# Q, K and V by three one-pass products of rounded parts instead of one fp32 product

## The chip, the cores and the metric

One core of a Trainium2 chip runs the whole program. The metric is the device time of one execution in microseconds; the median of the runs is compared.

## The reference

A language-model layer on 32 sequences of 512 tokens with 256 channels: an embedding gather, a two-way Mamba block with a residual, then an attention and mixture-of-experts block. Attention runs over the leading axis of the [32, 512, 256] activations, so each of the 512 batch columns is a causal sequence of 32 steps. The part that the change touches is the first projection (shortened):

```python
ln1 = _layer_norm(hidden_states, ln1_weight, ln1_bias)
qkv = jnp.einsum('sbh,oh->sbo', ln1, qkv_weight)      # 256 -> 384: 16 query, 4 key, 4 value heads of 16
scores = jnp.einsum('bgqsd,bgtd->bgqst', qb, kb) * scale
attn = jax.nn.softmax(jnp.where(causal, scores, min), axis=-1)
h1 = hidden_states + einsum(attn @ vb, proj_weight)
logits = layer_norm(h1) @ router_weight               # top 2 of 8 experts, then the expert products
```

All inputs and outputs are fp32.

## The kernel before

Three stages run one after the other: Mamba (64 turns), attention with routing (32 chunks), experts. A short routing stage stands between the last two. The change is in `attention_stage`.

A chunk `c` is 16 batch columns, 512 rows of 256 channels. Five engines run programs of their own, written out by hand in slots, one slot per chunk, and tied by counting semaphores.

TensorE's slot `c`: `scores(c)` (L1395), `turn_v(c)` (transposes of the values, L1385), `qk(c+1)` (the Q/K/V product of the next chunk, L1376), `turn2(c-1)` (transposes of the second norm's rows, L1445), `ranks(c-2)`, `router(c-1)` (L1454), `turn_p(c)` (transposes of the probabilities, L1405), `products(c)` (L1424), `project(c)` (L1433), `turn1(c+2)` (transposes of the normalised rows, L1366).

ScalarE's slot: exponentials of the four score banks (L1279), copies of the queries (L1259), keys (L1267) and values (L1274) out of PSUM, copies of the second norm's transposes (`x2t`, L1303), of the probabilities (L1286) and of the attention outputs (L1297), and at its end `lt_copy(c+2)` (L1251), which applies the norm's weight and bias to two transposed blocks of [128, 512] and leaves them in `lt`.

VectorE's slot: `add_projection(c-1)` (L1570), `stats2(c-1)` (L1576, L1580), `less_max(c)` in two halves (row maximum L1542, subtraction L1545), `v_copy(c)` (L1533), `normalise2(c-1)` (L1590), `sums(c)` (L1552, L1555), `keep_logits(c-1)` (L1597), `place(c-2)`, `stats1(c+2)`, `first_input`, `pick_experts(c-1)` and `normalise(c+2)` (L1525).

GpSimd's slot: `scales2(c-1)` (L1192, L1194), `base(c-1)` (L1209), `normalise(c)` of the probabilities (L1203), `scales1(c+2)` (L1183 to L1187), and from chunk 2 on `send(c-2)`, eight indirect transfers of rows to the experts' input (L1216). SyncE loads rows four chunks ahead and stores results.

`qk` makes three groups of [128, 512] (two of queries, one of keys and values), each of two fp32 products; the page shows each product as two records. The Mamba and expert stages already form some products from three one-pass products of rounded parts: `PARTS = ((0, 0), (0, 1), (1, 0))` names the pairs of part (0) and rest (1).

Of the kernel before, what the change touches and what calls it, by code (L numbers as in the profile page):

```python
# [17 lines left out]
F32 = mybir.dt.float32  # L18
F32R = mybir.dt.float32r
# [3 lines left out]
ALU = mybir.AluOpType  # L23
ACT = mybir.ActivationFunctionType
AX_X = mybir.AxisListType.X

P = 128
DM = 256
KD = DM // P
# [9 lines left out]
SEQ = 512  # L39
# [9 lines left out]
PARTS = ((0, 0), (0, 1), (1, 0))  # L49
# [909 lines left out]
NCH = 32  # L959
# [7 lines left out]
QT = 3  # L967
# [17 lines left out]
def attention_stage(nc, w, h1_dram, out, xd_dram, both_all):  # L985
# [8 lines left out]
    with ctx:  # L994
        def sb(name, shape, dt=F32):
            return ctx.enter_context(nc.sbuf_tensor(name, shape, dt))

        wq = sb("a_wq", [P, KD, QT, P])
        wp = sb("a_wp", [P, 2, DM])
        wr = sb("a_wr", [P, KD, NE])  # L1000
        lnw = sb("a_lnw", [P, 2, KD])
        lnb = sb("a_lnb", [P, 2, KD])
# [12 lines left out]
        r1 = sb("a_r1", [P, NCH * TT])  # L1015
        core = sb("a_core", [P, TT, DM])
        lt = sb("a_lt", [P, KD, SEQ])
        qt = sb("a_qt", [GD + S_A, BB, NQ, S_A])
        kb = sb("a_kb", [GD + S_A, BB, NG, S_A])
        vs = sb("a_vs", [P, BB, NG, S_A])  # L1020
# [38 lines left out]
        A = [ctx.enter_context(nc.psum_tensor(f"a_pa{i}", [P, SEQ], F32)) for i in range(4)]  # L1059
        B = [ctx.enter_context(nc.psum_tensor(f"a_pb{i}", [P, SEQ], F32)) for i in range(4)]  # L1060

        names = """c0 ld_w ld_h0 ld_h1 ld_h2 ld_h3 st1 rq1 core_ok t1_ps lt_ok qk_ps qk_ok v_ps v_ok s_ps mx_ok
          sub_ok ex_ok su_ok rc_ok p_ok pt_ps pt_ok av_ps ao_ok pr_ps fi_ok hh_ok bs_ok st2 ve2 rr2 x2_ok t2_ps x2t_ok
          lg_ps lg_ok st_b rt rk_ps od_ok scat""".split()
        S = {n: ctx.enter_context(nc.semaphore("a_" + n)) for n in names}
        block = ctx.enter_context(nc.Block())

        def wait_apart(eng, *waits):


            waits = [(s, v if isinstance(v, int) else eng.to_reg(v)) for s, v in waits]
            eng.wait_ge(S["c0"], 1)
            for semaphore, value in waits:
                if not (isinstance(value, int) and value <= 0):
                    eng.wait_ge(semaphore, value)

        def after(eng, name, value):

            if not (isinstance(value, int) and value <= 0):
                eng.wait_ge(S[name], value)  # L1080
# [164 lines left out]
        def _(act):  # L1245
            act.wait_ge(S["ld_w"], 16 * 5)

            def lt_copy(c):
                for k in range(KD):
                    act.wait_ge(S["t1_ps"], KD * c + k + 1)  # L1250
                    act.activation(lt[:, k, :], B[k][:], ACT.Identity, bias=lnb[:, 0, k:k + 1],  # L1251
                                   scale=lnw[:, 0, k:k + 1]).then_inc(S["lt_ok"], 1)

            def q_copy(c, q):

                act.wait_ge(S["qk_ps"], QT * c + q // 2 + 1)
                after(act, "s_ps", 4 * c)
                rows = slice(GD * (q % 2), GD * (q % 2 + 1))
                act.activation(qt[0:GD, :, q, :], B[q // 2][rows, :].rearrange("p (b s) -> p b s", b=BB), ACT.Copy  # L1259
                               ).then_inc(S["qk_ok"], 1)  # L1260
# [90 lines left out]
        def _(pe):  # L1351
            mm = nc.tensor.matmul
# [6 lines left out]
            def turn1(c):  # L1359
                pe.wait_ge(S["core_ok"], TT * (c + 1))  # L1360
                for k in range(KD):
                    if k == 0:
                        after(pe, "ao_ok", 8 * (c - 1))
                        after(pe, "qk_ok", QK * c)
                    for j in range(TT):
                        i = nc.tensor.transpose(B[k][:, j * P:(j + 1) * P], core[:, j, k * P:(k + 1) * P], ident[:])  # L1366
                    i.then_inc(S["t1_ps"], 1)

            def qk(c):

                pe.wait_ge(S["lt_ok"], KD * (c + 1))
                for t in range(QT):
                    if t == 2:
                        after(pe, "v_ok", 2 * c - 1)
                    for k in range(KD):
                        i = mm(B[t][:], wq[:, k, t, :], lt[:, k, :], start=(k == 0), stop=(k == KD - 1))  # L1376
                    i.then_inc(S["qk_ps"], 1)

            def turn_v(c):
# [89 lines left out]
                n.then_inc(S["rk_ps"], 1)  # L1469

            turn1(0)
            qk(0)
            turn1(1)

# [29 lines left out]
        def _(dve):  # L1504
            tt, ts, stt = nc.vector.tensor_tensor, nc.vector.tensor_scalar, nc.vector.scalar_tensor_tensor

            def stats1(c):
                dve.wait_ge(S[f"ld_h{c % RING}"], 16 * TT * (c // RING + 1))
                for j in range(TT):
                    i = nc.vector.bn_stats(stats[:, j, :], h1[c % RING][:, j, :])  # L1510
                i.then_inc(S["st1"], 1)
                wait_apart(dve, (S["st1"], 2 * c + 1))
                for j in range(TT):
                    i = nc.vector.bn_aggr(mv[:, j, :], stats[:, j, :])
                i.then_inc(S["st1"], 1)
# [12 lines left out]
            def v_copy(c):  # L1528

                for i in range(2):  # L1530
                    dve.wait_ge(S["v_ps"], 2 * c + i + 1)
                    after(dve, "av_ps", 4 * c)
                    tt(vb[:, 8 * i:8 * i + 8, :], B[V_BANK[i]][:].rearrange("p (b n) -> p b n", b=8),  # L1533
                       vmask[:].unsqueeze(1).to_broadcast([P, 8, NG * HD]), ALU.mult).then_inc(S["v_ok"], 1)

            def less_max(c, banks):

                for n in banks:
                    i = BANKS[n]
                    each = A[i][:].rearrange("p (b g t) -> p b g t", b=4, g=NG)  # L1540
                    dve.wait_ge(S["s_ps"], 4 * c + n + 1)
                    nc.vector.tensor_reduce(mx[:, 4 * i:4 * i + 4, :], each, AX_X, ALU.max).then_inc(S["mx_ok"], 1)  # L1542
                    dve.wait_ge(S["mx_ok"], 4 * c + n + 1)
                    after(dve, "pt_ps", 4 * c)
                    tt(ss[:, 4 * i:4 * i + 4], each,  # L1545
                       mx[:, 4 * i:4 * i + 4, :].unsqueeze(3).to_broadcast([P, 4, NG, S_A]), ALU.subtract
                       ).then_inc(S["sub_ok"], 1)
# [16 lines left out]
            def add_projection(c):  # L1564

                for n, i in enumerate((1, 0)):
                    dve.wait_ge(S["pr_ps"], 2 * c + n + 1)
                    dve.wait_ge(S["fi_ok"], TT * (c + 1))
                    after(dve, "bs_ok", c)
                    tt(hh[:, 2 * i:2 * i + 2, :], A[i][:].rearrange("p (j e) -> p j e", j=2),  # L1570
                       fi[:, 2 * i:2 * i + 2, :], ALU.add).then_inc(S["hh_ok"], 1)

            def stats2(c):
                for n, j in enumerate(BANKS):
                    dve.wait_ge(S["hh_ok"], 2 * c + n // 2 + 1)
                    i = nc.vector.bn_stats(st2[:, j, :], hh[:, j, :])  # L1576
                i.then_inc(S["st2"], 1)
                wait_apart(dve, (S["st2"], 2 * c + 1))
                for j in range(TT):
                    i = nc.vector.bn_aggr(mv2[:, j, :], st2[:, j, :])  # L1580
                i.then_inc(S["st2"], 1)
# [11 lines left out]
            def keep_logits(c):  # L1593
                dve.wait_ge(S["lg_ps"], c + 1)
                if not (isinstance(c, int) and c == 0):
                    dve.wait_ge(S["rt"], ROUTES * (c - 1) + PICKS)
                nc.vector.tensor_copy(lgc[:], B[3][:, 0:TT * NE].rearrange("p (j e) -> p j e", j=TT)  # L1597
                                      ).then_inc(S["lg_ok"], 1)
# [41 lines left out]
            def place(c, p):  # L1640
# [22 lines left out]
                tt(xs[p][:, :, AHEAD], first[:], xs[p][:, :, SECOND], ALU.subtract).then_inc(S["rt"], 1)  # L1663
                dve.wait_ge(S["rt"], at + 13)

            dve.wait_ge(S["c0"], TABLES)
            stats1(0)
            normalise(0)
# [3 lines left out]
            def slot(c, p):  # L1672
                first = isinstance(c, int) and c == 0
                if not first:
                    add_projection(c - 1)
                    stats2(c - 1)
                less_max(c, (0, 1))
                v_copy(c)
                if not first:
                    normalise2(c - 1, 1 - p)  # L1680
                less_max(c, (2, 3))
                sums(c)
                if not first:
                    keep_logits(c - 1)
                    if not (isinstance(c, int) and c < 2):
                        next_rows(c - 2)
                        place(c - 2, p)
                if c + 2 < NCH:
                    stats1(c + 2)
                first_input(c)  # L1690
                if not first:
                    pick_experts(c - 1)
                if c + 2 < NCH:
                    normalise(c + 2)

            slot(0, 0)
            slot(1, 1)
            for h in range(1, NCH // 2):
# [546 lines left out]
```

## Time and profile before

| what | us |
|---|---|
| median of 3 runs (lowest, highest) | 4533.55 (4532.99, 4534.39) |
| the profiled execution: its time, its span | 4532.11, 4530.2 |
| TensorE busy in the span | 4033.6 (89%) |
| VectorE, ScalarE, GpSimd busy | 3692.3, 2838.2, 2383.6 |
| mean granted clock of TensorE | 0.891 |

Busy times overlap, so a share says how full an engine is, not what sets the end. A matmul's start is recorded and its end is modelled. In the rows of the next section "idle before" is followed by what ended the idle time; "remote" marks a release that the profile can't name. The attention stage runs from about 2524 to 3510 us. The granted clock of 1 is 2.4 GHz, 0.5 is 1.2 GHz.

### The profile page before, as it was taken

What the parts mean: (1) busy time and instruction counts of PE and PEld (TensorE: products, weight loads), DVE (VectorE), ACT (ScalarE), POOL (GpSimd) and SP (SyncE); (2) the same over time, 40 slices, a digit from 0 to 9 for tenths busy, and PEclk for the clock granted to TensorE, in tenths of its full rate; (3) what the DMA queues carried; (4) which work ended last, traced back from release to release, by engine and by line L of the source; (5) the groups of instructions that cost most, each with busy time, mean ns of one, the idle gap of its engine ahead of it and who ended that gap; (6) DMA issues with size and microseconds to landing.
All of it is one profiled execution on the core that took longest, in us unless ns stands there. A gap on an engine that the chain in (4) does not pass through costs nothing. (4 is left out here: it accounts for less than half of the span.)

```text
span 4530.2 us, 69815 instructions
## 1 busy us (share of the span) xinstructions
PE 4033.6 (89%) x19212; PEld 2998.7 (66%) x19213; DVE 3692.3 (82%) x6988; ACT 2838.2 (63%) x4714; POOL 2383.6 (53%) x1989
## 2 busy tenths in 40 slices
PE   6999999999999999999999599898998199989998
PEld 4666666666666666666666477776777188878987
DVE  7999999999999999999999477777777266666666
ACT  5777777777777777777777455555555044444444
POOL 3545555555455555555454455556555455565555
PEclk8989898889898889888989788889888599999999
DMA  2212222212222222222222212222221255555555
GB/s 66 46 41 50 41 50 41 50 41 50 41 49 42 47 43 46 44 46 45 45 45 41 48 66 68 73 68 72 70 71 62 96 87 92 90 91 90 85 90 82
DMA packets 197950, 272.58 MB, mean 60 GB/s; under 512 B 23378, under 2 KB 142547, under 8 KB 197843
## 3 DMA queue, kind: packets, MB, share of 16 engines
q0 software_dynamic: 94720, 131.65, 16.6%
q1 hardware_dynamic: 99680, 137.43, 10.8%
q10 hardware_dynamic: 3442, 2.21, 0.2%
q8 instruction: 50, 0.82, 0.1%
q14 instruction: 58, 0.47, 0.0%
HBM read 121.07 MB, written 150.14 MB: 60 GB/s over the span
## 5 line engine op out<-in xcount | busy, mean ns | idle before, releaser
L608 PE MATMUL pj<-xt,win 128*128 128x512 f32 x3144 | 918.5, 451 | 13.7 <-DVE uc L793 10.5
L608 PEld LDWEIGHTS pj<-xt,win 128*128 128x128 f32 x3144 | 674.6, 217 | 200.1 <-issue 46.9
L2002 POOL DMA_INDIRECT out<-e_y,e_to x272 | 456.9, 1680 | 377.2 <-ACT e_y L2095 310.8
L300 POOL TENSOR_TENSOR r<-r,neg_half 128x4 f32<-128x4 f32 x64 | 91.0, 1422 | 842.7 <-ACT r L383 842.7
L793 DVE SCALAR_TENSOR_TENSOR uc<-pj,convw,uc 128x511 f32<-128x511 f32 (+2 forms) x780 | 516.8, 728 | 4.8 <-ACT uc L407 4.8
L656 PE MATMUL po<-yz,wout 128*128 128x512 f32 x1024 | 485.3, 630 | 28.2 <-ACT fb L486 28.2
L2052 PE MATMUL e_p<-e_w,e_a 128*128 128x256 f32 x3264 | 422.6, 288 | 48.4 <-DVE e_a L2150 48.4
L325 POOL TENSOR_TENSOR wk<-v,uc 128x512 f32<-128x512 f32 x260 | 333.5, 1283 | 246.3 <-DVE v L841 245.5
L2052 PEld LDWEIGHTS e_p<-e_w,e_a 128*128 128x128 f32 x3264 | 399.9, 194 | 59.0 <-DVE e_a L2150 53.4
L656 PEld LDWEIGHTS po<-yz,wout 128*128 128x128 f32 x1024 | 199.3, 199 | 311.5 <-issue 309.6
L2040 PE MATMUL e_p<-e_xt,e_w 128*128 128x512 f32 x1632 | 389.8, 395 | 6.0 <-DVE e_xt L2142 6.0
L2148 DVE CAST e_a<-e_af 128x512 fp32r<-128x512 f32 x272 | 165.7, 609 | 269.1 <-ACT e_af L2088 134.7
L2040 PEld LDWEIGHTS e_p<-e_xt,e_w 128*128 128x128 f32 x1632 | 304.2, 189 | 70.0 <-issue 6.4
L329 POOL TENSOR_TENSOR tp<-wk,bb 128x512 f32<-128x512 f32 x260 | 333.2, 1282 | 30.5 <-POOL wk L325 19.9
L677 PE MATMUL po<-wfus,fo 128*128 128x256 f32 x1024 | 238.1, 386 | 75.2 <-ACT fo L477 75.2
L1216 POOL DMA_INDIRECT expert_in<-a_xs,a_idx x256 | 250.3, 978 | 98.0 <-issue 79.6
L2095 ACT ACTIVATE e_y<-e_p,e_share 128x256 f32<-128x256 f32 x272 | 114.4, 472 | 295.1 <-PE e_p L2052 180.2
L848 DVE TENSOR_TENSOR_SCAN tp<-y,tp 128x512 f32<-128x512 f32 x256 | 291.7, 1198 | 0.0
L677 PEld LDWEIGHTS po<-wfus,fo 128*128 128x128 f32 x1024 | 189.3, 190 | 151.4 <-ACT fo L477 128.2
L2088 ACT ACTIVATE e_af<-e_p 128x512 f32<-128x512 f32 x272 | 162.9, 599 | 200.0 <-PE e_p L2040 198.3
L833 DVE SCALAR_TENSOR_TENSOR wk<-wk,lg 128x1024 f32<-128x1024 f32 x130 | 229.5, 1765 | 70.7 <-ACT lg L463 70.7
L415 ACT ACTIVATE zs<-pj 128x512 f32<-128x512 f32 x260 | 155.7, 599 | 168.9 <-PE pj L608 168.9
(246 smaller groups left out, 9193.1 us busy)
## 6 DMA issues: line engine op xcount, KB each, us to landing
e_x<-expert_in SPq DMA_DIRECT2D x138, 260.0 KB
bb<-bc SPq DMA_DIRECT2D x65, 512.0 KB, 5.4
h_rows<-fb POOLq DMA_DIRECT2D x64, 512.0 KB, 6.4
h_rows<-h0c SPq DMA_DIRECT2D x32, 512.0 KB
a_h<-h_rows SPq DMA_DIRECT2D x128, 128.0 KB
out<-a_bs SPq DMA_DIRECT2D x128, 128.0 KB
bc<-xd SPq DMA_DIRECT2D x65, 128.0 KB
e_w1s<-in_moe_w POOLq DMA_DIRECT2D x10, 512.0 KB, 4.2
```

The source lines that it names most:

```text
L325: pool.tensor_tensor(wk[:, m, :], v[:, m, :], uc[d][:, m, :], ALU.mult).then_inc(S["dtu_ok"], 1)
L329: pool.tensor_tensor(tp[:, m, :], wk[:, m, :], bb[d][:, 0, :], ALU.mult).then_inc(S["tp_ok"], 1)
L608: i = mm(pj[m][:], win[d][wp][:, k, c:c + P], xt[xp][:, k, :], start=(k == 0 and n == 0), stop=(k == KD - 1 and n == 2))
L656: i = mm(po[k][:], wout[d][:, m, k * P:(k + 1) * P], yz[:, m, :], start=(m == 0), stop=(m == MD - 1))
L677: i = mm(po[h][:, jj * DM:(jj + 1) * DM], fo[:, k, j * P:(j + 1) * P], wfus[d][:, k, :], start=(k == 0), stop=(k == KD - 1))
L793: stt(uc[d][:, m, to], pj[m][:, of], convw[d][:, m, tap:tap + 1], uc[d][:, m, to], ALU.mult, ALU.add).then_inc(S["cv"], 1)
L833: stt(wk[:, mm, :], wk[:, mm, :], 1.0, lg[:, mm, :], ALU.subtract, ALU.subtract).then_inc(S["g_ok"], 1)
L848: nc.vector.tensor_tensor_scan(tp[:, m, step], y[:, m, step], tp[:, m, step], 0.0, ALU.mult, ALU.add).then_inc(S["h_ok"], 1)
L1216: pool.indirect_dma_start(out=xd_dram, out_offset=bass.IndirectOffsetOnAxis(ap=idx[:, k, j:j + 1].bitcast(U32), axis=0), in_=xs[p][:, j, : ...
L2002: pool.indirect_dma_start(out=out, out_offset=bass.IndirectOffsetOnAxis(ap=to[n][:, j:j + 1].bitcast(U32), axis=0), in_=y[n][:, j, :], in_ ...
L2040: o = mm(p1[m][:], w1[i][wp][:, k, m * P:(m + 1) * P], xt[xp][:, k, :], start=(k == 0 and s == 0), stop=(k == KD - 1 and s == 2))
L2052: o = mm(p2[n][:, j, :], a[ap][:, m, (n * HT + j) * P:(n * HT + j + 1) * P], w2[i][wp][:, m, :], start=(m == 0 and s == 0), stop=(m == MF ...
```

## The change

Q, K and V come from fp32 parts that TensorE takes in one pass. The weights are split once by VectorE into a rounded copy and the rest (`split_weights`, ahead of the first statistics). For each chunk ScalarE copies each block of transposes twice, once into `lt` as before and once rounded into `ltr[0]`; VectorE subtracts the two into `ltr[1]` (`low`, two operations of [128, 512], in the slot between `stats2(c-1)` and `less_max(c)`; for chunk 0 ahead of slot 0). `qk` runs 18 one-pass products in place of 6 fp32 ones and waits for both parts.

```diff
+        wqr = [sb(f"a_wqr{h}", [P, KD, QT, P], F32R) for h in range(2)]
+        ltr = [sb(f"a_ltr{h}", [P, KD, SEQ], F32R) for h in range(2)]
...
                     act.activation(lt[:, k, :], B[k][:], ACT.Identity, bias=lnb[:, 0, k:k + 1],
                                    scale=lnw[:, 0, k:k + 1]).then_inc(S["lt_ok"], 1)
+                    act.activation(ltr[0][:, k, :], B[k][:], ACT.Identity, bias=lnb[:, 0, k:k + 1],
+                                   scale=lnw[:, 0, k:k + 1]).then_inc(S["lh_ok"], 1)
...
             def qk(c):
-                pe.wait_ge(S["lt_ok"], KD * (c + 1))
+                pe.wait_ge(S["lh_ok"], KD * (c + 1))
+                pe.wait_ge(S["ll_ok"], KD * (c + 1))
...
                     for k in range(KD):
-                        i = mm(B[t][:], wq[:, k, t, :], lt[:, k, :], start=(k == 0), stop=(k == KD - 1))
+                        for n, (wp_, xp) in enumerate(PARTS):
+                            i = mm(B[t][:], wqr[wp_][:, k, t, :], ltr[xp][:, k, :],
+                                   start=(k == 0 and n == 0), stop=(k == KD - 1 and n == 2))
...
             turn1(0)
+            pe.wait_ge(S["wq_ok"], 2)
             qk(0)
...
+            def split_weights():
+                dve.wait_ge(S["ld_w"], 16 * 5)
+                nc.vector.tensor_copy(wqr[0][:], wq[:]).then_inc(S["wq_ok"], 1)
+                dve.wait_ge(S["wq_ok"], 1)
+                tt(wqr[1][:], wq[:], wqr[0][:].bitcast(F32), ALU.subtract).then_inc(S["wq_ok"], 1)
+
+            def low(c):
+                after(dve, "qk_ps", QT * c)
+                for k in range(KD):
+                    dve.wait_ge(S["lt_ok"], KD * c + k + 1)
+                    dve.wait_ge(S["lh_ok"], KD * c + k + 1)
+                    tt(ltr[1][:, k, :], lt[:, k, :], ltr[0][:, k, :].bitcast(F32), ALU.subtract
+                       ).then_inc(S["ll_ok"], 1)
...
+            split_weights()
             dve.wait_ge(S["c0"], TABLES)
...
                     stats2(c - 1)
+                if c + 1 < NCH:
+                    low(c + 1)
                 less_max(c, (0, 1))
...
+            low(0)
             slot(0, 0)
```

## Rows read from the trace of the kernel before

**Rows 1.** The page: span, and TensorE's busy time, share and instructions.
```profile
span 4530.2 us, 69815 instructions
...
PE 4033.6 (89%) x19212; PEld 2998.7 (66%) x19213; DVE 3692.3 (82%) x6988; ACT 2838.2 (63%) x4714; POOL 2383.6 (53%) x1989
```

**Rows 2.** Table of stretches: length, then busy time of each engine, TensorE's clock, DMA.
```profile
2597.60:2623.10 25.50, 24.61 (x171) 20.53 (x172) 20.95 (x65) 16.91 (x31) 9.51 (x11) 0.94 0.12 41
2623.10:3473.90 850.80, 769.06 (x4762) 618.30 (x4762) 631.92 (x2212) 484.71 (x841) 493.09 (x505) 0.87 0.21 70
```

**Rows 3.** Timeline, GpSimd, one chunk: start, duration, line, tiles, idle before.
```profile
3268.84 1.07 POOL L1216 DMA_INDIRECT expert_in<-a_xs,a_idx  x1 [0.18 <-issue]
...
3277.86 0.96 POOL L1216 DMA_INDIRECT expert_in<-a_xs,a_idx  x1 [0.31 <-issue]
...
3279.17 1.04 POOL L1194 TENSOR_TENSOR a_rr<-a_ve,a_nh 128x4 f32<-128x4 f32 x1
```

**Rows 4.** Chain of waits from 2623 to 3474: total us, times, longest.
```profile
DVE a_mx L1542 <- remote: 73.4, 22, 4.4
```

**Rows 5.** Timeline, VectorE, two neighbouring chunks.
```profile
3249.56 0.69 DVE L1542 TENSOR_REDUCE a_mx<-a_pa 128x16 f32<-128x512 f32 x1 [4.27 <-remote]
...
3275.72 0.38 DVE L1580 BATCH_NORM_AGGREGATE a_mv<-a_st 128x2 f32<-128x6 f32 x4
3280.39 0.69 DVE L1542 TENSOR_REDUCE a_mx<-a_pa 128x16 f32<-128x512 f32 x1 [4.28 <-remote]
...
3294.07 0.19 DVE L1597 COPY a_lgc<-a_pb 128x32 f32<-128x32 f32 x1 [2.43 <-PE a_pb L1454]
```

**Rows 6.** Timeline, ScalarE, the same two chunks.
```profile
3257.07 1.21 ACT L1259 ACTIVATE a_qt<-a_pb 64x512 f32<-64x512 f32 x2 [1.16 <-PE a_pb L1376]
...
3276.07 0.78 ACT L1251 ACTIVATE a_lt<-a_pb,a_lnb,a_lnw 128x512 f32<-128x512 f32 x1 [1.18 <-remote]
```

**Rows 7.** Timeline, TensorE, the same two chunks.
```profile
3250.89 7.86 PE L1376 MATMUL a_pb<-a_lt,a_wq 128*128 128x512 f32 x12
...
3260.84 1.95 PE L1454 MATMUL a_pb<-a_wr,a_x2t 128*128 128x8 f32 x16 [0.89 <-ACT a_x2t L1303]
...
3274.29 3.74 PE L1395 MATMUL a_pa<-a_kb,a_qt 96*128 96x128 f32 x32
...
3281.12 5.42 PE L1376 MATMUL a_pb<-a_lt,a_wq 128*128 128x512 f32 x12
...
3290.45 3.58 PE L1454 MATMUL a_pb<-a_wr,a_x2t 128*128 128x8 f32 x16 [2.71 <-ACT a_x2t L1303]
```

**Rows 8.** Table of stretches, TensorE alone: length, busy, granted clock, DMA share, GB/s.
```profile
3250.90:3255.00 4.10, 4.10 (x6) 0.50 0.09 29
...
3281.10:3286.50 5.40, 5.40 (x16) 1.00 0.12 37
3290.50:3294.00 3.50, 3.50 (x17) 0.50 0.28 99
```

**Rows 9.** The page's groups: one-pass products of the Mamba and expert stages.
```profile
L608 PE MATMUL pj<-xt,win 128*128 128x512 f32 x3144 | 918.5, 451 | 13.7 <-DVE uc L793 10.5
...
L2040 PE MATMUL e_p<-e_xt,e_w 128*128 128x512 f32 x1632 | 389.8, 395 | 6.0 <-DVE e_xt L2142 6.0
```

**Rows 10.** Table of stretches, line 1376 alone (TensorE, then its weight loads).
```profile
2623.10:3473.90 850.80, 190.03 (x336) 75.99 (x336) 0.87 0.21 70
```

**Rows 11.** Groups by shape, VectorE: the expert stage's subtraction.
```profile
L2142 DVE TENSOR_TENSOR e_xt<-e_xf,e_xt 128x512 fp32r<-128x512 f32 x138 | 97.7, 708 | 4.8
```

**Rows 12.** Timeline, Mamba stage, VectorE and GpSimd.
```profile
2492.81 1.23 DVE L836 TENSOR_TENSOR wk<-y,wk 128x1024 f32<-128x1024 f32 x1
2492.95 1.97 POOL L280 DMA_INDIRECT g<-in_table,idc  x1 [0.31 <-issue]
```

**Rows 13.** Timeline, one of the eight chunks with a late copy.
```profile
2700.79 0.78 ACT L1251 ACTIVATE a_lt<-a_pb,a_lnb,a_lnw 128x512 f32<-128x512 f32 x1 [1.35 <-remote]
...
2701.58 0.69 DVE L1542 TENSOR_REDUCE a_mx<-a_pa 128x16 f32<-128x512 f32 x1 [1.90 <-remote]
```

More of the change, by code:

```diff
@@ L1060, in attention_stage @@
         B = [ctx.enter_context(nc.psum_tensor(f"a_pb{i}", [P, SEQ], F32)) for i in range(4)]
-        names = """c0 ld_w ld_h0 ld_h1 ld_h2 ld_h3 st1 rq1 core_ok t1_ps lt_ok qk_ps qk_ok v_ps v_ok s_ps mx_ok
+        names = """c0 ld_w ld_h0 ld_h1 ld_h2 ld_h3 st1 rq1 core_ok t1_ps lt_ok lh_ok ll_ok wq_ok qk_ps qk_ok v_ps v_ok s_ps mx_ok
           sub_ok ex_ok su_ok rc_ok p_ok pt_ps pt_ok av_ps ao_ok pr_ps fi_ok hh_ok bs_ok st2 ve2 rr2 x2_ok t2_ps x2t_ok
```

## The prediction, made before the changed kernel ran

> **What bounds the kernel now.** I read the page's busy shares, then the table of stretches, the timeline of one chunk engine by engine, and the chain of waits. The busy shares come first [rows 1]: TensorE is busy for 89% of the span, which suggests that fewer TensorE passes are time saved. The edited stage does not bear that out. The table of stretches [rows 2] compares a chunk without row transfers (chunk 1, from one transpose of the probabilities to the next: 25.5 us) with the 28 chunks that have them (850.8 us, 30.4 us each). TensorE's work in a chunk is the same in both, 24.6 us busy against 769.06/28 = 27.5, and the slower clock of the second (0.94 against 0.87) explains that difference. What is new is that GpSimd sends eight indirect transfers per chunk.
>
> The timeline shows what they do. GpSimd issues the eight from 3268.84 to 3278.82, and its next computation (L1194) ends at 3280.21 [rows 3]. VectorE finishes the layer-norm statistics (L1580) at 3276.10 and then sits idle for 4.28 us, until 3280.39, waiting for the scores; the release is marked remote [rows 5]. The scores' matmuls stand in TensorE's records from 3274.29 to 3278.03 [rows 7]. The chain of waits has that wait 22 times, 73.4 us in all [rows 4]. I read it as: completions of TensorE reach the other engines late while GpSimd generates descriptors, and all at once when it is done. Why is not in the trace.
>
> So the chunk is a loop. Send (10.0 us) and L1194 (1.4) release the scores at 3280.39; VectorE, ScalarE and TensorE then work up to the router at 3290.45, which ends at 3294.03; VectorE copies its logits at 3294.07 [rows 5, 7], chooses experts, places rows and does the next chunk's statistics, which GpSimd needs ahead of the next send. The Q/K/V product (qk, L1376) lies inside the loop in parallel with VectorE's max and subtraction. Whether it counts differs by chunk. In the chunk of 3280 it ran at the full clock (2.4 GHz) in 5.42 us, TensorE then stood idle, the router started 10.06 us after the release, and took 3.58 us at the half clock (1.2 GHz). In the chunk before, qk took 7.86 us, its first 4.1 at the half clock; the router started 3260.84 - 3249.56 = 11.28 us after the release and took 1.95 [rows 5, 7, 8]. There ScalarE waited 1.16 us for qk's second group [rows 6].
>
> **The change, term by term.** The sum is made against the profiled execution: span 4530.2 plus 1.9 us around it, 4532.1; the median of the three runs shown is 1.4 above.
>
> *The product itself.* Six fp32 products (12 records, 5.42 us at the full clock) become 18 one-pass products. The expert stage's one-pass products, at nearly the full clock, take 389.8/1632 = 0.239 us each; 18 make 4.30, a saving of 1.12. The Mamba stage's take 918.5/3144 = 0.292 at its mixed clock; 18 make 5.26, against qk's mean of 190.03/28 = 6.79, a saving of 1.53 [rows 9, 10]. In a fast-qk chunk none of it counts, since TensorE waits 2.71 us for ScalarE ahead of the router [rows 7]. The mean of 6.79 lies 56% of the way from 5.42 to 7.86, so some 16 chunks are slow. There the router can start earlier by at most 11.28 - 10.06 = 1.2 us. But an earlier end leaves TensorE idle, and in the chunk with idle time the router cost 3.58 instead of 1.95, so the gain can turn into a loss of 0.4. Between -1.2 and +0.4 I take -0.5, as the two rows show both outcomes: -8 us for 16 chunks (bounds -19 and +6).
>
> *ScalarE's second copy.* Two more copies of 0.78 us, price of the existing one [rows 6]. In the common chunk the second copy into lt ends at 3276.85, so the extra one ends by 3277.63; ScalarE's next work is the exponential, which follows VectorE's release of 3280.39. Hidden, cost 0. Without that cover it would cost 1.56 per chunk.
>
> *VectorE's rests.* Two subtractions of SBUF operands per chunk, at 0.71 us (the expert stage's same form) [rows 11]. They stand ahead of the max. The second can run from 3277.63 to 3278.34, inside the idle stretch that ends at 3280.39: hidden, as is qk's wait for it (qk starts at 3281.12). Behind that wait stand turn2, ranks and router on TensorE, and behind the rests' waits the max, the value copy and the second norm on VectorE, on which ScalarE's exponentials and turn2 wait; so a late rest would hold the whole loop.
> Eight chunks (3 to 8, 17 and 28, counted in the timeline) are different: the second copy starts at 2700.79, when VectorE's max comes at 2701.58 [rows 13]. There copy, second copy and rest end at 2700.79 + 1.56 + 0.71 = 2703.06, 1.5 us after the time at which the max starts now. A delay shifts the next chunks against the clock's falls, so I let half of them stay: 4 x 1.5 = +6 (bounds 0 and 8 x 1.5 = +12). In the two chunks without sends VectorE has no such idle stretch: 2 x 1.4 = +3, and the first product waits for 0.78 + 0.71 more, less the 1.1 saved: together +3 (bounds 0 and +5).
>
> *The rests beside the send.* They are VectorE operations with two SBUF inputs in the stretch in which GpSimd issues transfers. In the Mamba stage an indirect transfer that started at 2492.95, while a VectorE operation with two SBUF inputs ran until 2494.04, took 1.97 us instead of 0.96: it waited out the operation [rows 3, 12]. A transfer starts every 0.96 + 0.31 = 1.27 us, so a rest of 0.71 meets a start with chance 0.56 and costs it 0.35 on average: 0.2 each, 0.4 per chunk, straight on the loop. 29 chunks have both: +11 us (bounds 0, as most chunks' transfers today stay at 0.96, and 29 x 1.42 = +41).
>
> The Trainium skill (SBUF — State Buffer, "Who interferes with whom") says that a VectorE instruction with two SBUF inputs makes a GpSimd instruction that reads SBUF wait for its whole length; the transfer in [rows 12] agrees with it. The same section infers that a tensor-tensor operation does not hold up descriptor generation; by that this term is 0 and the sum 4534, and the same transfer speaks against it.
>
> *Splitting the weights.* Two VectorE operations of [128, 768] once, before the first chunk's rows land: nothing; uncovered it would be about 2 x 0.71 x 768/512 = 2.1 us from the same row [rows 11].
>
> Sum: -8 + 0 + 6 + 3 + 11 = +12, so 4544 for a profiled execution and 4545 for the median.
>
> **Rivals.** *Product on the path in every chunk, rests hidden (faster).* For it: 89% busy, the slow-qk chunks. Against it: the 25.5 us chunk and the idle time ahead of the router. It decides if nothing but TensorE holds the loop: 30 x 1.53 = -46 gives about 4490; at its weakest, 16 x 1.2 less the 3 at the start, 4518.
> *Rests fully on the loop (slower by much).* Each rest delays the send by its length: 29 x 1.42 = +41 in place of +11, 4575. For it the transfer in [rows 12]; against it the margin: it needs both rests to start just ahead of a transfer. It decides from 0.3 us per rest on.
> *The change does not shorten the product.* If one pass costs 0.292 us or more where it runs, as in the Mamba stage, while fast-qk chunks stay at 5.42, or if the clock falls earlier for the extra idle time, the -8 is gone: 4553.
>
> **How the numbers follow.** A measurement of this kernel tells about 0.2%, 9 us, from no change. The forecast, a near-cancellation with a small loss between 4525 and 4565, has a chance of 0.57: slower by over 0.2% 0.30, within 0.24, faster 0.03. The faster rival has 0.19 faster and 0.01 within, the full block 0.15 (slower), no gain 0.08 (0.05 slower, 0.03 within). Faster 0.22, within 0.28, slower 0.50. The range of 4512 to 4578 leaves out the strongest form of the faster rival and the top of the full block.
>
> **What the changed profile would show.** Right: qk at about 4.3 us per chunk at the full clock; VectorE's rests between L1580 and the max, and the idle time there shorter by 1.4; single indirect transfers of 1.2 to 1.6 us among those of 0.96; the max still starting just after L1194; more idle time ahead of the router. Wrong: chunks clearly under 30 us with the sends unchanged (qk was on the path), or the max starting behind a rest in most chunks (the rests are the wait), or all transfers at 0.96 (no blocking). The prediction falls above all with the loop: if the scores are released early because TensorE's completions come differently, each of its terms is mis-sized.

## The result, and the profile of the changed kernel

| kernel | median | lowest to highest | ratio to before, same chip | 95% interval |
|---|---|---|---|---|
| before | 4532.31 us | 4522.53 to 4535.93 | 1 | |
| after | 4549.55 us | 4539.53 to 4556.65 | 1.0038 | 1.0026 to 1.0050 |

The changed kernel is slower by 0.4%, 17 us; the forecast was 4545 us, a small loss. The size came out. Several of the terms that made it up did not.

The page of the changed kernel: span and busy times, to be read against [rows 1].
```profile
span 4547.0 us, 70425 instructions
...
PE 4017.6 (88%) x19404; PEld 3064.9 (67%) x19405; DVE 3737.1 (82%) x7054; ACT 2882.8 (63%) x4778; POOL 2393.3 (53%) x1989
```
TensorE does 16 us less work, in a span that is 17 us longer. The table of stretches answers to [rows 2]: chunk 1 without transfers, then the 28 chunks with them (length, busy time of the engines, TensorE's granted clock, DMA share, GB/s).
```profile
2601.46:2629.87 28.41, 25.44 (x178) 23.41 (x178) 22.18 (x67) 18.70 (x32) 10.06 (x10) 0.86 0.12 38
2629.87:3492.11 862.24, 758.65 (x4930) 679.86 (x4930) 669.49 (x2268) 522.72 (x896) 501.58 (x504) 0.84 0.20 69
```
The 28 chunks take 862.2 us instead of 850.8, and chunk 1 takes 28.4 instead of 25.5. In both the clock column has fallen: 0.87 to 0.84 and 0.94 to 0.86. The same table for the product alone (line 1382) answers to [rows 10].
```profile
2629.87:3492.11 862.24, 172.10 (x504) 128.27 (x504) 0.84 0.20 69
```
The product is 17.9 us shorter over 28 chunks, 0.64 each, at 172.10/504 = 0.341 us per pass. What the rest of TensorE did with it is in the groups (busy us, mean ns | idle time before them and what ended it), of before and then of after: router, transposes of the probabilities, transfers.
```profile
L1454 PE MATMUL a_pb<-a_wr,a_x2t 128*128 128x8 f32 x512 | 82.2, 297 | 41.5 <-ACT a_x2t L1303 41.5
...
L1405 PE MATMUL a_pa<-a_ident,a_ss 128*128 128x128 f32 x512 | 105.0, 390 | 1.3 <-POOL a_ss L1203 1.3
...
L1216 POOL DMA_INDIRECT expert_in<-a_xs,a_idx x256 | 250.3, 978 | 98.0 <-issue 79.6 <-DVE a_flag L1618 9.9 <-DVE a_xs L1663 8.6
```
```profile
L1461 PE MATMUL a_pb<-a_wr,a_x2t 128*128 128x8 f32 x512 | 86.6, 306 | 60.1 <-ACT a_x2t L1307 60.1
...
L1412 PE MATMUL a_pa<-a_ident,a_ss 128*128 128x128 f32 x512 | 102.8, 383 | 2.3 <-POOL a_ss L1205 2.3
...
L1218 POOL DMA_INDIRECT expert_in<-a_xs,a_idx x256 | 257.3, 1005 | 97.6 <-issue 80.4 <-DVE a_flag L1641 9.9 <-DVE a_xs L1686 7.4
```
All the product's records together went from 213.9 to 192.2 us. Of these 21.7 us 18.6 reappear as idle time ahead of the router (41.5 to 60.1), and the router costs 4.4 more.

What the half clock takes part in can be read from two chunks of this one trace, chunk 23 and chunk 25 (stretch, length, TensorE's busy time, clock, DMA share, GB/s), with TensorE's timeline of both: product, router, transposes.
```profile
3276.24:3307.01 30.77, 27.02 (x178) 0.85 0.21 72
3337.30:3365.37 28.07, 24.63 (x178) 0.94 0.21 72
```
```profile
3295.11 5.56 PE L1382 MATMUL a_pb<-a_ltr,a_wqr 128*128 128x512 f32 x18
...
3304.01 3.15 PE L1461 MATMUL a_pb<-a_wr,a_x2t 128*128 128x8 f32 x16 [2.14 <-ACT a_x2t L1307]
3307.01 2.37 PE L1412 MATMUL a_pa<-a_ident,a_ss 128*128 128x128 f32 x10
...
3355.13 6.01 PE L1382 MATMUL a_pb<-a_ltr,a_wqr 128*128 128x512 f32 x18
3363.56 1.95 PE L1461 MATMUL a_pb<-a_wr,a_x2t 128*128 128x8 f32 x16 [1.22 <-ACT a_x2t L1307]
```
Same code, same instruction counts, 2.7 us apart, at a clock of 0.85 and 0.94. In the longer one TensorE idled 2.14 us ahead of the router, which then took 3.15 us instead of 1.95; the transposes behind it began at the half clock too. But the router's clock is 1.2 of the 2.7 us. Another 1.0 was lost before the product, which starts 18.87 us into chunk 23 and 17.83 into chunk 25: in chunk 23 VectorE's first row maximum of the scores starts 11.53 us after the send's start, in chunk 25 after 7.27.

Now the rests beside the send: chunk 22, GpSimd, then VectorE and TensorE's scores. It answers to [rows 3, 5, 7].
```profile
3252.33 1.07 POOL L1218 DMA_INDIRECT expert_in<-a_xs,a_idx  x1 [0.18 <-issue]
...
3260.03 1.28 POOL L1218 DMA_INDIRECT expert_in<-a_xs,a_idx  x1 [0.31 <-issue]
3261.62 1.39 POOL L1218 DMA_INDIRECT expert_in<-a_xs,a_idx  x1 [0.30 <-issue]
...
3263.36 1.04 POOL L1196 TENSOR_TENSOR a_rr<-a_ve,a_nh 128x4 f32<-128x4 f32 x1
...
3259.79 0.69 DVE L1556 TENSOR_TENSOR a_ltr<-a_lt,a_ltr 128x512 fp32r<-128x512 f32 x1
3261.48 0.69 DVE L1556 TENSOR_TENSOR a_ltr<-a_lt,a_ltr 128x512 fp32r<-128x512 f32 x1 [1.00 <-ACT a_ltr L1255]
3263.87 0.69 DVE L1565 TENSOR_REDUCE a_mx<-a_pa 128x16 f32<-128x512 f32 x1 [1.70 <-remote]
...
3257.87 3.74 PE L1402 MATMUL a_pa<-a_kb,a_qt 96*128 96x128 f32 x32
```
Two rests run while transfers start, and both transfers are longer (1.28 and 1.39 us instead of 0.96). The send lasts from 3252.33 to 3263.01, 10.68 us instead of the 9.98 of [rows 3]. But the maximum starts at 3263.87, 11.54 us after the first transfer's start; in [rows 3, 5] it was 3280.39 - 3268.84 = 11.55. The send grew by 0.7 us and the release did not move. Nor is the release the end of `scales2`'s second operation (L1194 before, L1196 now): that ends at 3264.40, after the maximum has begun. The other chunks say the same: in 18 of the 28 the first maximum starts 11.52 to 11.63 us after the send's start, with sends of 9.93 to 10.68 us, and in the kernel before it starts after 11.5 to 11.7 us in 19 of the 28 (counted in the timelines).

Last, a chunk with a late copy (chunk 28): ScalarE's second pair of copies, VectorE's rest, GpSimd's residual sum, TensorE's product.
```profile
3443.34 0.78 ACT L1253 ACTIVATE a_lt<-a_pb,a_lnb,a_lnw 128x512 f32<-128x512 f32 x1 [2.06 <-remote]
3444.02 0.77 ACT L1255 ACTIVATE a_ltr<-a_pb,a_lnb,a_lnw 128x512 fp32r<-128x512 f32 x1
...
3444.89 2.31 DVE L1556 TENSOR_TENSOR a_ltr<-a_lt,a_ltr 128x512 fp32r<-128x512 f32 x1 [2.79 <-ACT a_ltr L1255]
3447.13 0.68 DVE L1565 TENSOR_REDUCE a_mx<-a_pa 128x16 f32<-128x512 f32 x1
...
3444.32 2.33 POOL L1211 TENSOR_TENSOR a_bs<-a_hh,a_h 128x1024 f32<-128x1024 f32 x1
...
3447.35 2.90 PE L1382 MATMUL a_pb<-a_ltr,a_wqr 128*128 128x512 f32 x6 [1.58 <-DVE a_ltr L1556]
```
The late rest meets GpSimd's sum of two SBUF tiles, already running, and takes 2.31 us instead of 0.69; maximum and product queue behind it. Chunks 2, 28 and 29 are the worst of this kind, with the maximum 14.3 to 14.6 us after the send's start; they are shown with the 25 chunks between them (columns as for chunks 23 and 25).
```profile
2629.87:2662.23 32.36, 27.74 (x177) 0.81 0.20 70
3426.33:3459.79 33.46, 28.17 (x177) 0.81 0.16 57
3459.79:3492.11 32.32, 27.56 (x178) 0.81 0.15 50
...
2662.23:3426.33 764.10, 675.18 (x4402) 0.84 0.21 70
```
The three take 98.14 us, the others 764.10/25 = 30.56 each: 98.14 - 91.69 = 6.5 us. Among the 25 are three milder ones (chunks 5, 9 and 21), in which the maximum starts right behind the second rest, 12.3 us after the send's start, 0.7 later than in the 18.

### The profile page after: what moved, and what is told of

It is laid out like the page before. It is cut to its first block and busy times, and to the rows that moved or that the text cites. A ratio compares the mean times of both kernels' runs of the same rounds, so it can differ in the third digit from the quotient of the medians.

```text
span 4547.0 us, 70425 instructions
## 1 busy us (share of the span) xinstructions
PE 4017.6 (88%) x19404; PEld 3064.9 (67%) x19405; DVE 3737.1 (82%) x7054; ACT 2882.8 (63%) x4778; POOL 2393.3 (53%) x1989
## 5 line engine op out<-in xcount | busy, mean ns | idle before, releaser
L1218 POOL DMA_INDIRECT expert_in<-a_xs,a_idx x256 | 257.3, 1005 | 97.6 <-issue 80.4
```

What stands on the lines that cost most here:

```text
L1218: pool.indirect_dma_start(out=xd_dram, out_offset=bass.IndirectOffsetOnAxis(ap=idx[:, k, j:j + 1].bitcast(U32), axis=0), in_=xs[p][:, j, : ...
```

## The experiments

My theory after the result had three parts. The product's saving turns into idle time ahead of the router and there costs the clock (clock theory). The parts are what made the kernel slower. The lengthened send is one way in which they cost time (blocked send). The rivals: that the parts cost nothing and the product itself is the loss; that the rests' place on VectorE costs, whatever the send does; that the product's wait for them costs. Each ratio is to the kernel before on the same chip and need not be the quotient of two medians. The median of the kernel before lies between 4513.47 and 4532.31 us in the four sets of runs, so ratios are compared here, not microseconds of different sets.

**1. The fp32 product put back, parts made and waited for.**
```diff
-                        for n, (wp_, xp) in enumerate(PARTS):
-                            i = mm(B[t][:], wqr[wp_][:, k, t, :], ltr[xp][:, k, :], ...
+                        i = mm(B[t][:], wq[:, k, t, :], lt[:, k, :], start=(k == 0), stop=(k == KD - 1))
```


> The changed kernel with the six fp32 products put back in qk (they read lt); the second copy, the rest and qk's waits for them stay. Loop theory (a chunk is paced by GpSimd's sends, what follows their release, and the router; the product is mostly off that path): the shorter product is worth 0 to 10 us, so this kernel is 4550 to 4562, 0.4 to 0.65% over the kernel before. Rival (the product is on the path in every chunk, and the parts cost about 50 us): 4575 or more, over 0.9%.

4537.64 us, ratio 1.0048 (1.0032 to 1.0064). The parts alone cost 0.5%, some 22 us, and the shorter product gives back 0.1%, which the intervals don't tell from nothing.

**2. The one-pass product without the rests.** All eighteen products read the rounded part; the fp32 copy, the rests and the wait for them are left out.
```diff
-                pe.wait_ge(S["ll_ok"], KD * (c + 1))
-                            i = mm(B[t][:], wqr[wp_][:, k, t, :], ltr[xp][:, k, :],
+                            i = mm(B[t][:], wqr[wp_][:, k, t, :], ltr[0][:, k, :],
-                if c + 1 < NCH:
-                    low(c + 1)
```


> 18 one-pass products, but all three with the rounded part of the rows; lt, the rest and the waits for it are gone, so the rest of the rows is left out of the result. ScalarE makes as many copies as before. Loop theory: the product alone brings 0 to 15 us, 4517 to 4532, and the router still falls to the half clock in chunks with idle time ahead of it. Rival (product on the path): 4490 or less.

4519.50 us, ratio 1.0012 (1.0003 to 1.0021). With its parts for nothing, the shorter product still gains nothing, where I had expected up to 15 us. And beside the one-pass product the parts (second copy, rests, wait) cost 0.3%, some 12 us (the changed kernel against this run, intervals apart), not the 22 of run 1. Its groups: product, router, transposes of the probabilities.
```profile
L1379 PE MATMUL a_pb<-a_ltr,a_wqr 128*128 128x512 f32 x576 | 173.7, 462 | 3.3 <-issue 2.1 <-ACT a_ltr L1253 1.0
...
L1458 PE MATMUL a_pb<-a_wr,a_x2t 128*128 128x8 f32 x512 | 92.1, 317 | 66.4 <-ACT a_x2t L1305 66.4
...
L1409 PE MATMUL a_pa<-a_ident,a_ss 128*128 128x128 f32 x512 | 107.0, 395 | 2.3 <-POOL a_ss L1205 2.3
```
The product's records are 40 us shorter than before (213.9 to 173.7 over all chunks). Idle time ahead of the router rises from 41.5 to 66.4 us, and router and transposes, which are untouched, take 92.1 + 107.0 = 199.1 us instead of 187.2.

**3. The rests from PSUM.** The rest is PSUM less the rounded part, so VectorE reads one SBUF operand. The norm's weight and bias are left out of the rest.
```diff
-                    tt(ltr[1][:, k, :], lt[:, k, :], ltr[0][:, k, :].bitcast(F32), ALU.subtract
+                    tt(ltr[1][:, k, :], B[k][:], ltr[0][:, k, :].bitcast(F32), ALU.subtract
```


> The changed kernel with the rest taken from the transposes in PSUM minus the rounded copy (the norm's weight and bias are left out of the rest): one SBUF operand instead of two, same length, same waits. Loop theory with blocked sends as one of its terms: the indirect transfers return from a mean of 1005 to about 978 ns, and 3 to 10 us of the loss go, 4539 to 4546. Rival (the blocked sends are the whole loss): 4532. Rival (no blocking by SBUF operands): transfers stay at 1005 ns, time stays at 4549.

4533.97 us, ratio 1.0042 (1.0029 to 1.0055). The group of transfers and that of the rests:
```profile
L1218 POOL DMA_INDIRECT expert_in<-a_xs,a_idx x256 | 250.0, 977 | 98.0 <-issue 79.4 <-DVE a_flag L1641 9.9 <-DVE a_xs L1686 8.7
...
L1556 DVE TENSOR_TENSOR a_ltr<-a_pb,a_ltr 128x512 fp32r<-128x512 f32 x64 | 43.4, 679 | 42.0 <-ACT a_ltr L1255 32.7 <-ACT a_lt L1253 5.5 <-issue 3.4
```
The mechanism is real: with one SBUF operand the transfers are back at 977 ns from 1005, and no rest is stretched. The time does not follow, though I had expected 3 to 10 us of it. The blocked send costs nothing that this can measure: by the two intervals up to some 6 us could hide (an estimate), the 11 of the prediction could not.

**4. Filler.** Twelve one-pass products per chunk into unused columns of the router's bank, between ranks and router; nobody reads them.
```diff
+            def fill(c, count):
+                pe.wait_ge(S["v_ok"], 2 * values_before(c, 1))
+                for n in range(count):
+                    mm(B[3][:, P:SEQ], wqr[0][:, 0, 0, :], ltr[0][:, 0, P:SEQ], start=True, stop=True)
...
+                    fill(c - 1, 12)
                     router(c - 1)
```


> The changed kernel with twelve extra one-pass products of 384 columns (2 us at the full clock) into an unused part of a PSUM bank, between ranks and router; their result is not used. Loop theory with the clock as a term: where TensorE now idles ahead of the router, the router keeps the full clock and takes 2.0 instead of 3.6 us; some 14 such chunks make -10 to -22 us, less up to 0.7 us in each other chunk: 4530 to 4545. Rival (the clock does not follow this idle time, or the extra products delay the router): 4549 to 4570.

4488.29 us, ratio 0.9945 (0.9933 to 0.9958): 0.9% under the changed kernel, from work added to the busiest engine. That is more than I expected. The 28 chunks, then router and transposes:
```profile
2626.83:3433.52 806.69, 752.23 (x5266) 662.30 (x5266) 677.21 (x2268) 515.71 (x897) 497.89 (x506) 0.93 0.21 74
```
```profile
L1412 PE MATMUL a_pa<-a_ident,a_ss 128*128 128x128 f32 x512 | 67.6, 288 | 2.4 <-POOL a_ss L1205 2.4
L1461 PE MATMUL a_pb<-a_wr,a_x2t 128*128 128x8 f32 x512 | 63.6, 260 | 8.3 <-ACT a_x2t L1307 8.3
```
The clock is 0.93 instead of 0.84. Idle time ahead of the router is 8.3 us instead of 60.1, and router and transposes take 131.2 us instead of 189.4. Something else changed with it: the first maximum starts 7.1 to 8.5 us after the send's start in 26 of the 28 chunks, where 18 stood at 11.5 to 11.6. How much of the gain is the clock itself and how much the earlier release of the scores, no run separates.

**5 to 8. The same question at a held clock.** Run 5 is the kernel before with three fp32 products of the same shape as filler, run 6 is run 1 with these, run 7 is run 2 with twelve one-pass fillers, run 8 is run 4 with 24.
```diff
+                    mm(B[3][:, P:SEQ], wq[:, 0, 0, :], lt[:, 0, P:SEQ], start=True, stop=True)
...
+                    fill(c - 1, 3)
```


> The kernel before, unchanged but for three fp32 products of 128x384 per chunk, whose result nobody reads, into the unused columns of the router's bank between the ranks and the router (in fp32 they keep TensorE about as long as the twelve one-pass products of the run with filler). Theory: the filler's gain is the clock's alone, and the Q/K/V product lies hidden behind VectorE and ScalarE when the clock is held. Then the kernel before gains as much as the kernel after did or a little more, since it has no parts to make: ratio 0.985 to 0.993, router at most 65 us in all. Rival: with the clock held TensorE is what the chunk waits for, so that the fp32 product's 5.4 us instead of 4.3 count in every chunk: 28 x 1.1 = 31 us, 0.7%, over the filler run's 0.9945, which is 0.998 to 1.002.

4486.67 us, ratio 0.9927 (0.9908 to 0.9945), as the theory expected. The gain comes with filler and clock, not with the one-pass product.

> The changed kernel with the fp32 product put back (the parts still made and waited for) and the same three fp32 filler products per chunk. Against the kernel before with filler it prices the parts alone at a held clock, against the changed kernel with filler (0.9945) the product alone. Theory (product hidden when the clock is held): 0.993 to 0.997, equal to 0.9945 within 0.2%. Rival (the product counts in every chunk): 0.7% over it, 1.001 or more.

4515.67 us, ratio 0.9987 (0.9972 to 1.0001): between the two expectations. Against run 5 the parts cost 0.6%; against run 4 the one-pass product is worth 0.4%, and here the intervals lie apart.

> One-pass products from the rounded part alone (eighteen as after; the rest of each operand and the fp32 copy are left out, so no rest is made and none is waited for), with the twelve one-pass filler products. Theory (the parts cost in the chunks whose copies come late and in the two without sends, some 12 us, clock or not): 0.2 to 0.4% under the filler run's 0.9945, which is 0.990 to 0.993. Rival (what the parts cost was itself the clock, through the longer wait of TensorE ahead of the product): nothing left at a held clock, 0.9935 to 0.9955.

4484.17 us, ratio 0.9918 (0.9900 to 0.9935): 0.3% under run 4, as the first theory expected, though the intervals touch. Against run 5 the product without rests is worth 0.1%, which is not told from nothing.

> The changed kernel with 24 filler products per chunk instead of twelve. They take some 2.3 us more, and TensorE's idle time ahead of the router in the run with twelve is 8.3 us over 32 chunks, 0.3 each, though up to 1.2 in single chunks. Theory (the router and what follows it go by when TensorE is free): the second twelve push the router back by 1.1 to 2 us per chunk, 28 x 1.1 to 2 = 31 to 56 us less the falls of the clock that still remain: ratio 0.998 to 1.007. Rival (only the clock matters, and the remaining falls vanish): 0.990 to 0.993.

4536.01 us, ratio 1.0029 (1.0017 to 1.0042). Twelve more give nearly the whole gain back: too much filler pushes the router back, and the rival (only the clock matters) falls.

VectorE's wait for the router's logits shows who is late, one row from the waits of each of runs 5, 6, 4 and 8 (total us, times, longest).
```profile
DVE a_lgc L1604 <- PE a_pb L1454: 57.2, 32, 6.5
```
```profile
DVE a_lgc L1625 <- PE a_pb L1459: 76.1, 32, 6.5
```
```profile
DVE a_lgc L1627 <- PE a_pb L1461: 46.3, 32, 6.5
```
```profile
DVE a_lgc L1627 <- PE a_pb L1461: 106.6, 32, 6.5
```
With the clock held TensorE is late for VectorE where fp32 product, parts and filler come together (76.1), and the one-pass product takes 29.8 us of that away (46.3).

**9 and 10. Which of the parts costs.** Run 9 is run 6 without the product's wait for the rests (kept for the first chunk); it still waits for ScalarE's second copy, which reads the bank that the product writes. Run 10 leaves the rests out as well.
```diff
-                pe.wait_ge(S["ll_ok"], KD * (c + 1))
```
```diff
-                if c + 1 < NCH:
-                    low(c + 1)
```


> The run with fp32 product and filler (parts made, 0.9987), but the product no longer waits for VectorE's rests, which nobody reads: only for ScalarE's second copy, which reads the bank that the product writes. Three theories of the 0.6% between this family and the kernel before with filler (0.9927). Rests on VectorE: their 1.4 us ahead of the max in every chunk are the cost, waited for or not: 0.997 to 1.000. Wait: the product's later start behind the rests is the cost, as TensorE is the limit once the clock is held: 0.992 to 0.995. Copies on ScalarE: 0.997 to 1.000 here and in the next run too.

4515.03 us, ratio 0.9995 (0.9979 to 1.0010).

> The same without VectorE's rests (left out but for the weights' split, and nobody reads them): the kernel before with filler plus ScalarE's second copy, for which the product waits. Rests on VectorE, or the wait for them: 0.991 to 0.9945, as the kernel before with filler. Copies on ScalarE (the product starts 0.8 us later per chunk, since the second copy holds the bank that it writes): 0.997 to 1.000.

4493.23 us, ratio 0.9945 (0.9927 to 0.9962). Of the three theories that of the rests on VectorE holds in both runs. From run 5 on, step by step: second copy +0.2% (not told from nothing), rests +0.5% (intervals apart), wait for the rests -0.1% (nothing). The rests cost, waited for or not. The 28 chunks of run 10, then of run 6:
```profile
2623.11:3438.15 815.04, 765.91 (x4931) 591.99 (x4930) 642.94 (x2212) 516.04 (x896) 492.55 (x504) 0.94 0.21 73
```
```profile
2626.64:3464.02 837.38, 779.96 (x4930) 594.04 (x4930) 676.51 (x2268) 512.64 (x897) 495.16 (x506) 0.92 0.21 71
```
VectorE is busy 676.5 - 642.9 = 33.6 us longer and the chunks take 22.3 more, so by these sums a third of the rests was hidden. The path can be followed in chunk 29, run 10 and then run 6: the first transfer of the send, then the maxima of the first two banks of scores.
```profile
3416.59 1.07 POOL L1218 DMA_INDIRECT expert_in<-a_xs,a_idx  x1 [0.18 <-issue]
...
3422.56 0.66 DVE L1569 TENSOR_REDUCE a_mx<-a_pa 128x16 f32<-128x512 f32 x1
...
3426.58 0.69 DVE L1569 TENSOR_REDUCE a_mx<-a_pa 128x16 f32<-128x512 f32 x1 [2.64 <-remote]
```
```profile
3439.38 1.06 POOL L1218 DMA_INDIRECT expert_in<-a_xs,a_idx  x1 [0.18 <-issue]
...
3446.74 0.69 DVE L1570 TENSOR_REDUCE a_mx<-a_pa 128x16 f32<-128x512 f32 x1
...
3450.70 0.69 DVE L1570 TENSOR_REDUCE a_mx<-a_pa 128x16 f32<-128x512 f32 x1 [2.55 <-remote]
```
In this chunk the first maximum waits for nothing in either run: it starts 5.97 us after the send's start without the rests and 7.36 with them, later by their length. The second then waits for a release, after 9.99 and 11.32 us. In run 10 the first starts after 5.7 to 6.2 us in 21 of the 28 chunks, in run 6 after 7.2 to 7.7 in 26; the second comes on average 0.9 us later in run 6, and a chunk takes 0.8 us more. So here the rests stand on VectorE's own path to the scores. That this alone makes the chunks longer, no run shows.

The product of run 6 begins 17.2 us or more after the transposes of the probabilities in 23 of the 28 chunks, that of run 10 in 15 (counted in the timelines). The wait for the rests is not what makes that cost: run 9, without it, is as slow. The profiled execution of run 9 (span 4495.1) was the fastest of its runs (4497.12 to 4532.38), so its trace does not show what most of them do.

**11 and 12. Less filler:** two fp32 products in the kernel before, and eight one-pass products in the changed one.

> The kernel before with two fp32 filler products per chunk instead of three. Theory (three hold the clock but push the router back in the chunks whose Q/K/V product starts late, so there is an optimum between none and three): 0.988 to 0.992. Rival (the clock needs the third: the router is at the half clock in more chunks): 0.994 to 0.998.

4475.41 us, ratio 0.9897 (0.9880 to 0.9913). It beats both kernels, the changed one by 1.4%, and is the fastest run here.

> The changed kernel with 8 one-pass filler products per chunk instead of 12. Theory (the same optimum; 24 cost 0.8% more than 12): 0.990 to 0.994. Rival (the clock falls again ahead of the router): 0.996 to 1.001.

4485.71 us, ratio 0.9925 (0.9911 to 0.9939). Eight are no worse than twelve; both first theories held. At the better filler of either kernel the change still costs 0.3% (the intervals just overlap).

## Why the prediction was right in its size, and where its steps failed

*What bounds the chunk.* That the product is not the bound held: runs 1 and 2 make it 0.1% better and 0.1% worse. That send and L1194 set the release of the scores failed. In the 18 chunks above it stands 11.5 to 11.6 us after the send's start, however long the send is, and in 13 of them ahead of the end of `scales2`'s second operation. The step's reading of the clock was rough too: 24.6 x 0.94/0.87 makes 26.6 us, not the 27.5 that TensorE was busy in a chunk with sends.

*The product, -8.* That little of it counts held, against the faster rival. The gain itself is not shown: -0.1% beside the parts (run 1 against after, about -4.5 us, not told from 0) and +0.1% without them (run 2). The step's own warning, that an earlier end leaves TensorE idle and the router at the half clock, was weighed too lightly: in run 2, 40 us of product bring nothing. The working price was wrong too: 0.64 us saved per chunk where 1.1 to 1.5 were reckoned, as a pass took 0.341 us at this kernel's clock and not 0.239 to 0.292.

*The second copy, 0.* Held within what run 10, at the held clock, can tell: +0.2%.

*Rests in late chunks, +6.* The three late chunks are 6.5 us over the others. But there are three such chunks, and three milder ones at 0.7 us, and not the eight that the step took over from [rows 13]; each of the three costs 2.2 us rather than 1.5, since the late rest meets GpSimd's sum and takes 2.31 us in chunk 28 (1.23 and 1.26 in the other two). The Trainium skill (SBUF — State Buffer, "Who interferes with whom") makes a VectorE instruction with two SBUF inputs and a GpSimd instruction that reads SBUF exclude one another, the one issued first holding the other off. This row agrees with it, with GpSimd first.

*Chunks without sends, +3.* The measured chunk 1 lost 2.9 us, twice the 1.4 of the step, and for another reason: with the clock held, chunk 1 takes 25.31 us with the parts (run 6) and 25.13 without the rests (run 10). Of the 2.9 the rests' own length makes 0.2, and what remains goes with the clock (0.94 to 0.86). That fall comes with the parts: in run 2, one-pass product without them, chunk 1 takes 25.02 us at 0.94. The rows are of runs 6, 10 and 2.
```profile
2601.33:2626.64 25.31, 25.31 (x178) 20.13 (x178) 22.17 (x67) 18.44 (x33) 10.02 (x12) 1.00 0.12 41
```
```profile
2597.98:2623.11 25.13, 25.13 (x178) 20.19 (x178) 20.95 (x65) 18.25 (x32) 9.86 (x11) 1.00 0.14 45
```
```profile
2595.33:2620.35 25.02, 23.58 (x177) 21.64 (x178) 20.95 (x65) 17.04 (x31) 9.53 (x11) 0.94 0.13 42
```

*Rests beside the send, +11.* This step failed. The mechanism is there, the sum of the longer transfers was even near (+7.0 us over the kernel), but "straight on the loop" was wrong: run 3 takes the blocking away and gains nothing.

*The rests hidden in the common chunk, 0.* In the changed kernel this held for 18 of the 28 chunks, in which the rests end before the release. It failed as a rule: the step took the idle stretch ahead of the maximum as given. Where the release comes earlier, as in the runs with filler, little covers the rests, and run 9 against run 10 puts them at 0.5%, some 23 us, without any wait for them.

So the forecast's parts at +20 (6 + 3 + 11) lie between +12 (against run 2) and +22 (run 1) by luck: the largest term, the blocked send, cost nothing measurable. What took its place in the changed kernel can be estimated from the one trace: 6.5 for the three late chunks, 3 x 0.7 = 2 for the milder ones and 2.9 for chunk 1 make some 11 us. Why the parts cost more beside the fp32 product, here and with filler (0.6% against 0.3%), stays open.

## What to carry to other kernels

Shortening a product that ends in idle time bought nothing here (run 2), and the router behind it ran longer: ask what TensorE does next, before counting passes. Where a short group of products follows an idle stretch, filler in that stretch is a cheap test; sized to the stretch, it was worth 1.0% here, and 24 products in place of 8 gave nearly all of it back (run 8). An idle stretch on VectorE ahead of a wait is cover only as long as the wait lasts: before the operands are changed, add the new operations alone and time the kernel (run 1 did this here).

## What the runs showed of the hardware

- Work that nobody reads made the kernel faster: three fp32 products per chunk in the kernel before gave a ratio of 0.9927, twelve one-pass products in the changed one 0.9945 where it stood at 1.0038. In the changed kernel TensorE's granted clock over the 28 chunks rose from 0.84 to 0.93, and the router took 63.6 us in all instead of 86.6.
- VectorE's wait for the scores ended 11.54 us after the send's start where the send took 10.68 us, and 11.55 where it took 9.98, though TensorE's record of the scores ends 2.3 and 2.4 us earlier. What holds them is not in the trace.
- GpSimd's addition of two SBUF tiles held a VectorE subtraction of two SBUF tiles off, 2.31 us instead of 0.69; such subtractions lengthened indirect transfers that started beside them to 1.28 and 1.39 us from 0.96.
